# Layer 1: the third query projection and the weighted sum change places; layer 0: the factor of one half moves into an eviction

## The edit

In layer 0, VectorE no longer multiplies the reciprocals of the softmax sums by the share (0.5 for the registers, 1 for the rest) in each of the 24 steps. GpSimd waits for the reciprocal itself. ScalarE's eviction of the weighted sums, one instruction per block, becomes three: two with a scale of 0.5 for the registers' two parts, and one for the rest.

In layer 1, TensorE's third query projection (`rope(blk, 2)`) goes from the end of the even step into the odd step, behind the first half of `turn_back` and ahead of the fourth projection. In the even step the weighted sum (`weigh`) now stands ahead of the second projection instead of behind the third. ScalarE's copy of the second projection (`raw(blk, 0)`) goes behind its eviction of the weighted sum.

```diff
@@ layer 0 @@
-                        pool.wait_ge(d_shared, n + 1)
+                        pool.wait_ge(d_inverted, n + 1)
                         pool.tensor_tensor(by_key(n), by_key(n), per_head(n, 2), ALU.mult).then_inc(d_scaled, 1)
...
-                        act.activation(o_sb[:, blk % 2].rearrange("p (b x) q -> p b x q", b=2),
-                                       o_ps[:, :, 0:SPB // 2 * QV].rearrange("p b (x q) -> p b x q", q=QV),
-                                       ACT.Copy).then_inc(d_kept, 1)
+                        kept = o_sb[:, blk % 2].rearrange("p (b x) q -> p b x q", b=2)
+                        sums = o_ps[:, :, 0:SPB // 2 * QV].rearrange("p b (x q) -> p b x q", q=QV)
+                        act.activation(kept[:, :, :, 0:REG], sums[:, :, :, 0:REG], ACT.Copy, scale=0.5)
+                        act.activation(kept[:, :, :, S:QV], sums[:, :, :, S:QV], ACT.Copy, scale=0.5)
+                        act.activation(kept[:, :, :, REG:S], sums[:, :, :, REG:S], ACT.Copy).then_inc(d_kept, 1)
...
                         v.reciprocal(st[:, 2, :], st[:, 1, :]).then_inc(d_inverted, 1)
-                        v.wait_ge(d_inverted, n + 1)
-                        v.tensor_scalar(st[:, 2, :], st[:, 2, :], 0.5 if n % KINDS == VIRT else c("share")[:, 0:1], None,
-                                        ALU.mult).then_inc(d_shared, 1)
@@ layer 1, TensorE @@
                         rope(blk, 1, ROPE1)
+                    if part == 2:
                         pe.wait_ge(f_kt, blk + 1)
                         pe.wait_ge(f_kl, blk + 1)
                         after(pe, f_added, 2 * (blk - 3) + 2)
                         rope(blk, 2, ROPE2)
-                    if part == 2:
                         pe.wait_ge(f_raw, 2 * blk + 1)
                         rope(blk, 3, ROPE3)
...
-                    if t < STEPS:
-                        project_in(t // SPB2, t % SPB2 * 2 + 1)
+                    if t < STEPS and t % SPB2 == 1:
+                        project_in(t // SPB2, 3)
                     if 0 <= n < STEPS:
                         weigh(n)
+                    if t < STEPS and t % SPB2 == 0:
+                        project_in(t // SPB2, 1)
@@ layer 1, ScalarE @@
-                    if t < STEPS and t % SPB2 == 0:
-                        raw(blk, 0, ROPE1)
...
                         act.activation(o_sb[:, n // SPB2 % 2, 4 * (n % SPB2):4 * (n % SPB2) + 4].rearrange("p x m q -> p (x m q)"),
                                        o_ps[:], ACT.Copy).then_inc(f_kept, 1)
+                    if t < STEPS and t % SPB2 == 0:
+                        raw(blk, 0, ROPE1)
```

More of the change, by code:

```diff
@@ L61, in shape_constants @@
     cols["is_reg_row"] = (q < REG)[:, None]
-    cols["share"] = np.where(q < REG, 0.5, 1.0)[:, None]
     cols["far_key"] = np.broadcast_to(np.where(k >= REG, MASK, 0.0)[None], (P, S))
@@ L771, in build @@
             o_ps = ps(ph, "d_o_ps", [P, 2, BLK])
-            (d_qz, d_bd, d_scored, d_topped, d_shifted, d_exped, d_summed, d_inverted, d_shared, d_scaled,
+            (d_qz, d_bd, d_scored, d_topped, d_shifted, d_exped, d_summed, d_inverted, d_scaled,
              d_turned, d_moved, d_weighed, d_kept, d_projected, d_added) = (
                 sem(n) for n in ("d_qz", "d_bd", "d_scored", "d_topped", "d_shifted", "d_exped", "d_summed",
-                                 "d_inverted", "d_shared", "d_scaled", "d_turned", "d_moved", "d_weighed", "d_kept",
+                                 "d_inverted", "d_scaled", "d_turned", "d_moved", "d_weighed", "d_kept",
                                  "d_projected", "d_added"))
```

## What the kernel has to compute

```python
# layer 0 attention
x_pos = masked_attn(pos)
x_neg = masked_attn(~pos)
reg_out = (x_pos[:, :REG] + x_neg[:, :REG]) * 0.5          # REG = 5
tok_out = jnp.where(pos[:, :, None, None], x_pos[:, REG:], x_neg[:, REG:])
out = jnp.concatenate([reg_out, tok_out], axis=1).reshape(Bx, Nx, Cx)
return out @ W_proj + b_proj
...
# layer 1 attention
q = (x @ Wq).reshape(b, t, H, D).transpose(0, 2, 1, 3)     # H = 16, D = 64
kv_latent, k_rope = (ckv[:, :, :R], ckv[:, :, R:])         # R = 16
q = jnp.concatenate([q_nope, _rope(q_rope)], axis=-1)
k = jnp.concatenate([kv, _rope(k_rope)], axis=-1)
att = jnp.einsum('bhqd,bhkd->bhqk', q, k) / jnp.sqrt(jnp.float32(D))
...
y = jnp.einsum('bhqk,bhkd->bhqd', att, v)
return y.transpose(0, 2, 1, 3).reshape(b, t, H * D) @ Wo
```

## The kernel as it stood

| what | value |
|---|---|
| time, median of 3 runs | 614.25 us (610.28 to 614.46) |
| profiled execution: time, span | 613.61 us, 611.8 us |
| busy over the span | TensorE matmul 488.5 us (80%), VectorE 403.6 (66%), ScalarE 262.4 (43%), GpSimd 187.4 (31%) |
| layer 0 attention, 114 to 210 us | TensorE 81.27 us, VectorE 88.41, ScalarE 64.99, GpSimd 42.41 |
| layer 1 attention, 279 to 431 us | TensorE 133.60 us, VectorE 102.26, ScalarE 81.40, GpSimd 100.81 |

### One profiled run, no edit

One profiled execution on the slowest core, in us unless ns is written; L12 is line 12 of the kernel. 1 busy time (PEld: TensorE's weight loads), 2 busy tenths in 40 slices (PEclk: granted clock), 3 DMA queues, 4 the chain that ended last, 5 costly groups with the idle time before them and its releaser, 6 DMA issues. The chain is left out here.

```text
span 611.8 us, 18229 instructions
## 1 busy us (share of the span) xinstructions
PE 488.5 (80%) x7481; PEld 289.9 (47%) x7481; DVE 403.6 (66%) x688; ACT 262.4 (43%) x469; POOL 187.4 (31%) x188
## 2 busy tenths in 40 slices
PE   4767992789799659768889988987567359999996
PEld 1266660356565547624556565655422133444442
DVE  4470887599999636757777567755224766767664
ACT  2532432467767544525556545653334302222221
POOL 2006100254445323224757755775310000000000
PEclk9965997779999865889999999999778879999999
DMA  6612220011111011111111111110000000100001
GB/s 176 168 26 69 51 54 0 7 23 26 25 26 14 3 37 57 45 38 45 42 32 31 24 43 39 24 23 4 0 1 1 1 0 1 35 18 17 18 17 35
DMA packets 45281, 19.83 MB, mean 32 GB/s; under 512 B 23537, under 2 KB 42626, under 8 KB 45202
## 3 DMA queue, kind: packets, MB, share of 16 engines
q1 hardware_dynamic: 43954, 17.24, 12.6%
q10 hardware_dynamic: 1248, 1.47, 0.8%
HBM read 7.74 MB, written 2.10 MB: 16 GB/s over the span
## 5 line engine op out<-in xcount | busy, mean ns | idle before, releaser
L1366 POOL TENSOR_TENSOR f_rows<-f_rows,f_stat 128x1024 f32<-128x1024 f32 x32 | 61.3, 1914 | 57.7 <-DVE f_stat L1439 35.3
L897 POOL TENSOR_TENSOR d_rows<-d_rows,d_stat 128x1024 f32<-128x1024 f32 (+1 forms) x24 | 39.0, 1626 | 56.9 <-DVE d_stat L957 56.8
L1734 ACT ACTIVATE tanh<-g_ps 128x512 f32<-128x512 f32 x36 | 21.5, 597 | 77.6 <-PE g_ps L1696 68.2
L1747 DVE SCALAR_TENSOR_TENSOR gated<-tanh,g_ps 128x512 f32<-128x512 f32 x36 | 24.7, 687 | 24.6 <-ACT tanh L1734 24.6
L1192 PE MATMUL q_ps<-yn_f,wq_rope 128*128 128x512 f32 x64 | 33.5, 634 | 5.8 <-DVE y_f L1423 3.1
L1437 DVE TENSOR_REDUCE f_stat<-f_rows 128x32 f32<-128x1024 f32 x16 | 19.4, 1214 | 26.0 <-ACT f_rows L1341 26.0
L1696 PE MATMUL g_ps<-yn_f,wg 128*128 128x512 f32 x64 | 33.2, 600 | 1.3 <-PEq L1550 1.3
L1718 PE MATMUL dn_ps<-hidden,wd 128*128 128x512 f32 x64 | 33.2, 600 | 1.1 <-DVE hidden L1760 1.1
L1700 PE MATMUL u_ps<-yn_f,wu 128*128 128x512 f32 x64 | 32.7, 592 | 0.0
L1317 ACT ACTIVATE f_p_t<-f_t_ps 128x512 f32<-128x512 f32 x32 | 19.3, 603 | 27.8 <-PE f_t_ps L1257 27.8
L838 PE MATMUL d_t_ps<-con,d_rows 128*128 128x128 f32 x160 | 25.3, 303 | 7.2 <-POOL d_rows L897 7.2
(11 more groups left out here) (270 smaller groups left out, 1156.7 us busy)
## 6 DMA issues: line engine op xcount, KB each, us to landing
k_f<-in_x_dram SPq DMA_DIRECT2D x8, 256.0 KB, 3.0
x_st<-in_x_dram SPq DMA_DIRECT2D x8, 256.0 KB, 2.9
k_x<-k_f SPq DMA_DIRECT2D x128, 16.0 KB
k_r<-k_r SPq DMA_DIRECT2D x64, 32.0 KB, 2.0
out_dram<-total_t SPq DMA_DIRECT2D x8, 256.0 KB, 2.3
w_st<-w_subj_t SPq DMA_DIRECT2D x31, 64.0 KB, 1.9
k_r<-k_r SPq DMA_DIRECT2D x24, 64.0 KB, 2.2
k_l<-k_l SPq DMA_DIRECT2D x8, 128.0 KB, 2.6
```

What stands on the lines that cost most here:

```text
L897: pool.tensor_tensor(by_key(n), by_key(n), per_head(n, 2), ALU.mult).then_inc(d_scaled, 1)
L1366: return pool.tensor_tensor(r, r, stat[:, n % 3, which, :].unsqueeze(2).to_broadcast([P, PAIR * H1, S]), op)
L1747: v.scalar_tensor_tensor(out=gated[:, 0, :], in0=tanh[:, m % 2, :], scalar=1.0, in1=g_ps[m % 2][:], op0=ALU.add, op1=ALU.mult).then_inc(h_ ...
```

## A guess before measuring

The prediction took the queue copying the keys to bound layer 0 and TensorE to set layer 1's pace: 614.25 - 2.6 (layer 0) - 3.4 (layer 1) = 608.3 us, taken as 608.5, range 603.5 to 613.

## Timing with the edit

The kernel now needs 0.61% less time.

The kernel after takes 612.04 us in the median of 20 runs (607.93 to 618.85), beside 617.06 us for the kernel before in 20 runs on the same chips. The ratio of the two is 0.9939, with a 95% interval of 0.9912 to 0.9966. The ratio leaves out the executions more than 1.5% above the fastest of their kernel, so it is not the ratio of the two medians. On the 614.25 us that the forecast started from, this is 3.7 us less (2.1 to 5.4). So the change helps, by less than 1%.

A forecast was written before the change was run, and what follows sets the result against it.

The forecast's parts named there:

- Layer 1 forecast at 3.4 us: Layer 1: TensorE's waits for VectorE to empty the banks, 3.1 us, filled by the weighted sum, plus a little from ScalarE's evictions.
- only moves: Layer 1: the third query projection merely changes place, and its readers on VectorE have slack.
- Layer 0 not paced by VectorE: Layer 0: the queue copying the keys takes 11.6 us per block, so most of the share's 9 us does not count.
- 0.39 us per step: Layer 0: the share's cost on VectorE in each of 24 steps, 9 us if all of it counted.
- Layer 0 forecast at 2.6 us: Layer 0: 3 us saved by removing the share from VectorE, less about 0.4 us for ScalarE's three-part eviction.
- some eight steps of 0.39 us: Layer 0: the share's price counts only before the copy queue saturates and after the last copy, 3 us.
- 0.4 for ScalarE: Layer 0, last block: ScalarE's three-part eviction lies on the path only there and costs about 0.4 us by estimate.
- The counter-case: Layer 1: the late third projection holds VectorE, fourth projection and scores 0.9 us in each of eight blocks, ending at 615.5 us.

## Review

### Why the prediction was right about layer 1 and too high in layer 0

**The main cause.** The time falls by 0.61% (0.34 to 0.88%), or 3.7 us (2.1 to 5.4) where 5.8 us were forecast. Most of it comes from layer 1, where TensorE used to stand still after five of its eight output projections until VectorE had emptied the two banks that both projections use, 3.1 us in all. The change puts the weighted sum, which needs neither bank, into that gap: the waits are gone, and the five blocks around them took 98.4 us in place of 101.9. Layer 1's whole stretch, from the first query projection to the last output projection, took 177.8 us in place of 181.4 with layer 1's part alone, and 178.7 with the whole change, while the part in layer 0 alone timed only 1.2 us faster (3.8 faster to 1.4 slower). With the new order of layer 1 alone the kernel was 4.7 us faster (2.1 to 7.3) and the five blocks took 98.4 us; with the third projection's move alone it was unchanged, at a ratio of 0.9998, with 101.7 us in the five blocks.

**Layer 1 forecast at 3.4 us: right.** The forecast named this wait, priced it at 3.1 us with a little on top, and held that the third projection "only moves". For the whole change the traces show 2.7 us less over layer 1's stretch (178.7 against 181.4 us), 3.5 us less over the five blocks with the waits, and the wait itself gone. Layer 1's part alone timed 2.2 us faster (4.6 to nothing).

**Layer 0 not paced by VectorE, though it is the busiest engine there: right.** The forecast said that most of the 0.39 us per step would be lost because the queue that copies the keys sets the pace. The intervals between the last three registers' scorings were 11.63 and 11.62 us before and 11.56 and 11.65 us with the share gone. Cutting the copies by half while keeping the share made the kernel 4.5 us faster. Taking the share out on top of that gave another 4.7 us (four runs only, all below those with half of the copies alone), or 0.32 us per step in the trace. With the full copies the same edit gave 1.2 us, with an interval that includes zero. The Trainium skill's page "DMA: Bandwidth & Descriptors", in its section "Measured (HBM→SBUF, 128 partitions, SWDGE, issued from GpSimd)", warns that small transfers, under 64 KB, are dominated by their descriptors. The copies here have 16 KB each and run between places inside the core, which is another path, and no run here changes their size. What the trace shows is that the 16 transfer engines were only 19% busy between 144 and 191 us before, while a block's copies filled 11.6 us.

**Layer 0 forecast at 2.6 us: too high; this is the step that failed.** It counted "some eight steps of 0.39 us", those "ahead of the queue's saturation and after the last copy", 3 us less 0.4 for ScalarE. After the last copy a gain came: from the eighth registers' scoring to the next stage 26.2 us before, 25.1 after (25.9 in another trace with the share, at the same mean clock of 0.93). Ahead of the saturation it came only in part. From the second to the fourth registers' scoring the kernel before took 24.80 us, the one after 24.24 and the one with layer 0's part alone 24.27, so 0.55 us in six steps. Together the traces hold 1.3 to 1.7 us of gain where 2.6 were counted; the timed 1.2 us (3.8 faster to 1.4 slower) is too wide to tell the two apart. There were two reasons why the early steps gave so little. In the kernel after, TensorE already waits for the copies at the third registers' scoring (timeline of TensorE after, 100 to 216 us):

```profile
130.84 0.62 PE L814 MATMUL d_s_ps<-class_k,virt_q 8*128 8x256 bf16 x8 [0.83 <-DMA k_x<-k_f]
142.88 0.62 PE L814 MATMUL d_s_ps<-class_k,virt_q 8*128 8x256 bf16 x8 [1.70 <-DMA k_x<-k_f]
155.29 1.04 PE L814 MATMUL d_s_ps<-class_k,virt_q 8*128 8x256 bf16 x8 [1.99 <-DMA k_x<-k_f]
168.59 0.62 PE L814 MATMUL d_s_ps<-class_k,virt_q 8*128 8x256 bf16 x8
```

The queue issued its 96 copies in 72.2 us before and in 72.6 us after, both from 117.7 us on. After, TensorE's clock was at its full level from 120 us on (0.78 before, from 120 to 130 us), and with that the stage ran into the queue at the third block, so "ahead of saturation" was a stretch that hardly existed. And where the copies were not yet waited for, TensorE was the limit, on a clock not yet at its full level: from 130 to 140 us it was busy for all 10 us, before at a granted clock of 0.87 and with layer 0's part alone at 0.89, and there it waited for no copies until the fifth registers' scoring. The forecast looked at one block late in the stage and counted the rest by it.

**A cost that the forecast did not have.** From the fourth to the sixth registers' scoring the kernel took 24.35 us before (23.8 to 24.7 in three other traces with all copies and the share), 25.71 after and 26.12 with layer 0's part alone. In both of the latter TensorE's granted clock fell to its lower level. The four microseconds from 156 us on, after (length, then busy time of TensorE, weight loads, VectorE, ScalarE and GpSimd, then clock, share of the transfer engines, GB/s):

```profile
156.00:160.00 4.00, 4.00 (x69) 1.68 (x66) 0.15 (x1) 0.00 (x0) 2.48 (x5) 0.50 0.17 23
```

and before:

```profile
156.00:160.00 4.00, 4.00 (x152) 2.62 (x152) 3.90 (x7) 1.78 (x4) 1.23 (x1) 1.00 0.16 21
```

A clock of 0.50 is 1.2 GHz, 1.00 is 2.4 GHz. The scores of the registers there took 3.67 us, where they take 1.96 at the full clock, and VectorE stood idle behind them. TensorE had waited 1.99 us for the copies just ahead, and 2.39 us in the run with layer 0's part alone. The Trainium skill's page "TensorE: Matmul & The Clock Gate" says in its section "What's actually happening" that the throttled state is the default and that activity releases it; by that, an engine made to wait longer is nearer to losing its clock. The length of the wait does not decide it in these traces: with layer 1's part alone TensorE waited 2.31 us at the same place, and with only the third projection moved 2.50 us, and the clock stayed at its full level in both. And the drop does not need the missing share: with only layer 1's order changed, the share still in place, TensorE waited 1.34 us for the copies at the seventh registers' scoring, its scores took 3.63 us, and its clock fell (the scoring, the scores and two microseconds of them):

```profile
179.76 0.62 PE L815 MATMUL d_s_ps<-class_k,virt_q 8*128 8x256 bf16 x8 [1.34 <-DMA k_x<-k_f]
180.31 3.63 PE L827 MATMUL d_s_ps<-k_x,q_z 64*32 64x256 f32 x64
...
182.00:184.00 2.00, 2.00 (x41) 0.84 (x26) 0.20 (x1) 0.00 (x0) 1.72 (x1) 0.56 0.18 22
```

No run here isolates the drop: with all copies it came in both traces without the share and in one of four with it, so whether the missing share makes it likelier or it fell by chance is open. It cost some 1 to 2 us in the two traces without the share, which is about as much as the share gained elsewhere in layer 0.

**The counter-case.** The forecast feared that the third projection, late in the odd step, holds VectorE and the scores by 0.9 us per block. That did not come about. VectorE's first work on the third projection and the next scores, before and then after:

```profile
361.71 0.69 DVE L1401 TENSOR_TENSOR q_a<-q_ps,con 128x512 f32<-128x512 f32 x1 [0.68 <-PE q_ps L1192]
364.07 0.33 PE L1241 MATMUL f_s_ps<-causal_b,own_b 32*32 32x256 bf16 x16
...
363.31 0.69 DVE L1401 TENSOR_TENSOR q_a<-q_ps,con 128x512 f32<-128x512 f32 x1 [1.49 <-PE q_ps L1190]
364.06 0.33 PE L1239 MATMUL f_s_ps<-causal_b,own_b 32*32 32x256 bf16 x16
```

Counted from the start of the output projection (357.10 us before, 357.89 after), VectorE starts its work on the third projection 4.61 us later before and 5.42 after, so it is indeed held by 0.8 us. But the next scores start 6.97 us later before (364.07) and 6.17 after (364.06), 0.8 us earlier: VectorE had that much slack, and TensorE gained 0.62 us of wait and a little more.

### What to carry to other kernels

The busiest engine of a stage is not its limit when a queue stands behind it: compare the interval between two equal events with what each engine and each queue needs for one of them, in several blocks and not one, before a saving is counted. On an engine that works in program order, work which needs nothing from a shared buffer belongs between the last writer of that buffer and the next one; here such a swap removed 3.1 us of waits and shortened the five blocks around them by 3.5 us. A part that brings little now may pay later: taking the multiplication by the share off VectorE was worth 0.32 us per step as soon as the copies were halved.

### What the runs showed of the hardware

The stage between the layers, the same in all eight kernels, took 47.3 to 49.8 us, with TensorE's clock rising at different moments in it (mean granted clock 0.63 to 0.72). That spread of 2.5 us is as large as the effects looked for here, so two profiled executions can't be compared by their ends, only by stretches at the same clock. ScalarE's eviction of 592 elements per row took 0.66 us, and the same elements in three instructions of 80, 80 and 432 took 0.25, 0.24 and 0.55 us, but with starts 0.13 us apart: from the first start to the last end 0.80 us, and so 0.14 us more rather than the 0.4 us that was estimated. Copies of 16 KB from one place in the core to another, issued by the sync engine's queue without a pause, came at 0.72 us each (10 in 7.24 us), with the 16 transfer engines 19% busy.
